# Row scores and maxima of two attention batches between the last blocks of the first FFN

### Which function is being tuned?

```python
def _L0_attn_ref(x, Wq, Wk, Wv, Wo, bo):
    ...
    left = x[..., :E // 2]
    q = (left @ Wq.T).reshape(N, S, H, Dh)
    k = (left @ Wk.T).reshape(N, S, H, Dh)
    v = (left @ Wv.T).reshape(N, S, H, Dh)
    energy = jnp.einsum('nqhd,nkhd->nqkh', q, k)
    att = jax.nn.softmax(energy / scale, axis=2)
    out = jnp.einsum('nqkh,nkhd->nqhd', att, v)
    ...
    return out @ Wo.T + bo

x = L0_attn_x      # 16 batches x 256 tokens x 128, fp32
x = x + 0.5 * ffn(_layernorm(x))    # 8 experts, the best 2 of each token, hidden 256
x = x + _L0_attn_ref(_layernorm(x), ...)     # 16 heads of 4
x = x + 0.5 * ffn(_layernorm(x))
```

### Which lines change?

Steps 0 and 1 are gone. Their 32 units of rows and maxima stand in the last eleven FFN blocks, three a block, all in PSUM bank 5; bank 4 alone takes the FFN's turned tokens in the last ten blocks, and the second matmuls use one bank from block -20 on. Batches 0 to 3 are prepared in the hooks of the blocks -20 to -1, and batches 0 to 2 loaded there. Step 2 is the first step. Batch 4 is prepared within step 3, and the batches after it in the step two before theirs, batches 5 to 7 at other units than before. GpSimd's list of gathers, sums and norms is ordered anew for the first steps.

```diff
-    TWO_BANKS = range(21, ONE - 14), range(ONE + 14, first_block(PARTS))
+
+    TWO_BANKS = range(21, ONE - 20), range(ONE + 14, first_block(PARTS))
...
+    def turned_bank(q):
+        return XT[0] if q in range(ONE - 10, ONE) else XT[q % 2]
...
-        wait(pe, xT_done, q - 1)
+        for before in [i for i in range(q) if turned_bank(i) == turned_bank(q)][-1:]:
+            pe.wait_ge(xT_done, before + 1)
         for i in range(2):
-            mm = pe.transpose(ps[:, XT[q % 2], i * P:(i + 1) * P], m["x"][:, q % XR, i, 0:P], const["ident"][:])
+            mm = pe.transpose(ps[:, turned_bank(q), i * P:(i + 1) * P], m["x"][:, q % XR, i, 0:P], const["ident"][:])
...
+            if k == 0:
+                rows(0)
...
-    def pe(pe, q, own):
+    def pe(pe, q, own, rows=nothing):
         if q in own:
-            pe_first(pe, q)
+            pe_first(pe, q, rows)
         if q + AHEAD in own:
             if some(q + AHEAD)[1] and q + AHEAD not in expert:
                 pe_experts(pe, q + AHEAD)
             pe_x(pe, q + AHEAD)
+        rows(1)
         if q - Y_LAG in own:
             pe_second(pe, q - Y_LAG)
+        rows(2)
...
+        maxima(0)
         for k in range(CH):
             dve.wait_ge(silu_done, CH * q + k + 1)
             nc.vector.scalar_tensor_tensor(out=m["act"][:, q % 2, k], in0=ps[:, q % 2 * 2 + k, SLOTS:2 * SLOTS],
                                            scalar=route["col"](part, at, CH + k), in1=m["silu"][:, q % 2, k],
                                            op0=ALU.add, op1=ALU.mult).then_inc(act_done, 1)
+            maxima(k + 1)
...
+    EARLY_ROWS = 5
...
-    BEFORE = dict(marks=-30, stats0=-15, stats1=-13, norm0=-13, xT0=-12, project0=-11, rem0=-10, piece0=-9, norm1=-10,
-                  xT1=-9, pieces0=-7, operands0=-5, project1=-4, rem1=-3, piece1=-2)
+
+    MARKS = -30
+    READY = 4
+    STATS, NORM, TURN, PROJECT = (-20, -17, -14, -9), (-18, -15, -11, -6), (-17, -14, -10, -5), (-16, -12, -7, -1)
+    REM, PIECE, OUT, OPERANDS = (-15, -11, -6), (-14, -10, -5), (-13, -9, -3), (-13, -8, -3)
+    TURN_MAX, SEND_MAX = -4, -2
+    ROWS, A_BLOCK = -11, 3
...
-        for s in range(NB + 2):
+        for s in range(2, NB + 2):
...
+    SOON = dict(moments=3, variance=4, norm=9, xT=11, project=15)
+    LATER = dict(moments=6, variance=7, norm=10, xT=12, project=15)
+    FOURTH = dict(moments=0, variance=0, norm=2, xT=4, project=6, rem=7, piece=8)
+
+    def prepared(s, name, k):
+
+        if name in ("rem", "piece"):
+            return [READY] if (s, k) == (3, FOURTH[name]) else [s + 1] if k == 0 and s + 1 != READY and valid(s + 1) else []
+        bs = [b for b in (s + 1, s + 2) if valid(b) and b >= READY and s == (3 if b == READY else b - 2)]
+        return [b for b in bs if k == (FOURTH if b == READY else LATER if b < 8 else SOON)[name]]
...
+    def row_bank(n):
+        return SA[n % len(SA)] if n >= UR * 2 else EARLY_ROWS
...
+            before = [i for i in range(max(n - len(SA), 0), n) if row_bank(i) == row_bank(n)]
+            if before:
+                wait(pe, max_done, before[-1] + 1)
...
+    def pool_first_steps(pool):
+
+        pool_piece2(pool, 3)
+        pool_gathers(pool, 4)
+        pool_combine(pool, 4)
+        pool_gathers(pool, 5)
+        pool_rstd(pool, 4)
+        pool_combine(pool, 5)
+        pool_bias(pool, 4)
+        pool_rstd(pool, 5)
+        pool_piece2(pool, 4)
+        pool_gathers(pool, 6)
+        pool_bias(pool, 5)
+        pool_gathers(pool, 7)
+        pool_combine(pool, 6)
...
+        if s + 1 == READY:
+            sp_max(sp, s - 1, (sl - 1) % 4)
         if valid(s + 1):
             sp_pieces(sp, s + 1)
...
+    def early_row(n, i):
+
+        at = (n - ROWS) * A_BLOCK + i
+        return divmod(at, UR) if ROWS <= n < 0 and at < 2 * UR else None
+
+    def pe_early_rows(pe, n, i):
+        if early_row(n, i):
+            b, k = early_row(n, i)
+            for j in range(2):
+                pe_rows(pe, b, b, k, j)
+
+    def dve_early_max(dve, n, i):
+        if early_row(n, i):
+            b, k = early_row(n, i)
+            dve_max(dve, b, k)
+            if k == UR - 1:
+                dve_m(dve, b)
+
     def pe_before(pe, n):
-        for b in range(2):
-            if n == BEFORE[f"xT{b}"]:
-                pe_xT(pe, b)
-            if n == BEFORE[f"project{b}"]:
-                pe_project(pe, b)
+        for b in range(READY):
+            if n == TURN[b]:
+                pe_xT(pe, b, b - 2, 0)
+            if n == PROJECT[b]:
+                pe_project(pe, b, b - 2, 2)
+        if n == TURN_MAX:
+            pe_mT(pe, 0)
...
+        for b in range(READY - 1):
+            if n == OUT[b]:
+                if b == 0:
+                    sp.wait_ge(kq_zeroed, 16 * NB)
+                sp_pieces(sp, b)
+            if n == OPERANDS[b]:
+                sp_operands(sp, b, b)
+        if n == SEND_MAX:
+            sp_max(sp, 0, 0)
```

More of the change, by code:

```diff
@@ L152, in macaron @@
                                gate_b=gate_b, b0=b0T, b1=b1T),
-                          (wqk, wv, wo, bo_sb), x_rows, kq_dram, ps, route, blocks, attn["before"], attn_loaded, kq_zeroed)
+                          (wqk, wv, wo, bo_sb), x_rows, kq_dram, ps, route, blocks, attn["before"], attn["rows"], attn["maxima"], attn_loaded, kq_zeroed)
         with ExitStack() as late:
@@ L680, in steps, with nothing @@
         return range(own.start - AHEAD, own.stop + Y_LAG + 1), own
+    def turned_bank(q):
+        return XT[0] if q in range(ONE - 10, ONE) else XT[q % 2]
+    def nothing(i):
+        return None
     def y_bank(q):
@@ L784, in act, with dve_act @@
             act_y(act, q - Y_LAG)
-    def dve_act(dve, q):
+    def dve_act(dve, q, maxima=nothing):
         part, at = block_part(q)
@@ L814, in dve_to, with dve @@
         nc.vector.tensor_tensor(m["weight"][:, q % IR], m["more"][:, q % 2], weights[:, :, 0], ALU.add).then_inc(to_ready, 1)
-    def dve(dve, q, own, between):
+    def dve(dve, q, own, between, maxima=nothing):
         if q in own:
-            dve_act(dve, q)
+            dve_act(dve, q, maxima)
         between(q)
@@ L974, in run_steps @@
     def run_steps(eng, step):
-        for s in range(NB + 2):
+        for s in range(2, NB + 2):
             step(eng, s, s % 4)
-    AT = dict(turned=9, xT=11, otok0=13, project=15, mT=2, otok1=6, oTs=9, out=11, values3=1, values0=5,
+    AT = dict(turned=9, otok0=13, mT=2, otok1=6, oTs=9, out=11, values3=1, values0=5,
               cols=UR + 15)
     USES = {MISC_A: ("logits", "positions", "turned", "xT", "otok0", "project"), MISC_B: ("mT", "otok1", "oTs", "out", "cols")}
-    BATCH = dict(project=2, xT=2, mT=-1, otok1=-3, oTs=-3, out=-3, otok0=-2)
+    BATCH = dict(mT=-1, otok1=-3, oTs=-3, out=-3, otok0=-2)
     ROUTE = 5
+    SOON = dict(moments=3, variance=4, norm=9, xT=11, project=15)
[6 more added lines that the diff above has]
+        return [b for b in bs if k == (FOURTH if b == READY else LATER if b < 8 else SOON)[name]]
     SEARCH = dict(logits=UR + 3, best=UR + 3, index=UR + 4, tanh=UR + 4, pick=UR + 5, weights=UR + 6, positions=UR + 8,
@@ L1002, in misc_bank @@
     def misc_bank(name, b):
-        return MISC_A if b >= 2 else MISC_B
+        return MISC_A if b >= READY else MISC_B
     def misc_uses(s, bank):
-        if s < 0:
-            return [(name, [(semaphore, s + 3)]) for name, semaphore in (("xT", xT_done), ("project", rem_done))
-                    if bank == MISC_B]
+        if s < 2:
+            if bank == MISC_A:
+                return []
+            b = s + 2
+            return [(0, [(xT_done, b + 1)])] + ([(1, [(mT_copied, 1)])] if s == 1 else []) + [(2, [(rem_done, b + 1)])]
         uses = []
         route_g = turn(s, 0)[0]
-        for name in sorted(USES[bank], key=lambda name: use_at(name, route_g) % UR):
-            if name in BATCH:
+        for name in USES[bank]:
+            if name in ("xT", "project"):
+                for k in range(UR):
+                    for b in prepared(s, name, k):
+                        uses.append((k, [(xT_done if name == "xT" else rem_done, b + 1)]))
+            elif name in BATCH:
                 b = s + BATCH[name]
-                semaphore = dict(project=rem_done, xT=xT_done, otok0=norm_done, mT=mT_copied, otok1=norm_done,
-                                 oTs=oTs_copied, out=x_updated)[name]
+                semaphore = dict(otok0=norm_done, mT=mT_copied, otok1=norm_done, oTs=oTs_copied, out=x_updated)[name]
                 value = dict(otok0=2 * b + 1, otok1=2 * b + 2).get(name, b + 1)
                 if valid(b):
-                    uses.append((name, [(semaphore, value)]))
+                    uses.append((AT[name], [(semaphore, value)]))
             else:
@@ L1023, in misc_uses, with misc_free @@
                 if u == use_at(name, g) and (name != "cols" or ends_part(GROUPS + g)):
-                    uses.append((name, route["through"](name, GROUPS + g)))
-        return uses
```

(134 more changed lines are left out.)

18 lines of the change are left out of this document (9 added, 9 removed).

### Where does the old version spend its time?

One profiled execution on the slowest core, in us unless ns is written; L12 is line 12 of the kernel. 1 busy time (PEld: TensorE's weight loads), 2 busy tenths in 40 slices (PEclk: granted clock), 3 DMA queues, 4 the chain that ended last, 5 costly groups with the idle time before them and its releaser, 6 DMA issues.

```text
span 635.1 us, 14479 instructions
## 1 busy us (share of the span) xinstructions
PE 541.5 (85%) x4465; PEld 371.1 (58%) x4465; DVE 415.1 (65%) x1578; ACT 367.1 (58%) x867; POOL 374.0 (59%) x458
## 2 busy tenths in 40 slices
PE   3439999999998888989898988999989999999940
PEld 2338888899897333434343434343336888989930
DVE  6946656523334978889898888988723674544516
ACT  2105454445553158887878787877774555556520
POOL 3778755870140766656788886635235667766640
PEclk9999999999999559999999999999996999999975
DMA  8877537585453323322323332321023556555429
GB/s 270 265 227 247 181 113 250 187 275 175 161 170 96 84 79 92 91 74 72 86 63 88 85 101 67 87 82 46 15 85 102 168 178 215 179 187 167 155 81 353
DMA packets 69546, 90.47 MB, mean 142 GB/s; under 512 B 11712, under 2 KB 49568, under 8 KB 69472
## 3 DMA queue, kind: packets, MB, share of 16 engines
q1 hardware_dynamic: 55360, 67.09, 33.7%
q0 software_dynamic: 8640, 17.97, 9.4%
q10 hardware_dynamic: 5472, 4.49, 2.2%
HBM read 35.13 MB, written 31.74 MB: 105 GB/s over the span
## 4 chain that ended last, share of the span: by engine, by line
PE 48%; DVE 15%; POOL 11%; issue 9%; DMA 6%; ACT 6%; SPq 5%; ACTq 0%; POOLq 0%; DVEq 0%
PE ps L722 19%; PE ps L736 9%; DVE attn_nm L1369 7%; PE ps L1084 5%; PE ps L1053 4%; POOL x_rows L468 3%; PE ps L711 3%; POOL attn_yg L1277 2%; ACT attn_pt L1187 2%; DMA experts_x<-x_rows 2%; POOL route_rstd L300 2%; PE ps L1124 2%; DMA attn_qa<-kq_pieces 1%; SPq L851 1%; POOL y_tokens L829 1%
## 5 line engine op out<-in xcount | busy, mean ns | idle before, releaser
L1369 DVE TENSOR_REDUCE attn_nm<-ps 128x2 f32<-128x512 f32 x256 | 166.1, 683 | 21.1 <-PE ps L1069 19.9
L468 POOL DMA_INDIRECT x_rows<-route_xn,route_rows x128 | 126.3, 986 | 79.0 <-DVE route_rows L452 43.3
L1187 ACT ACTIVATE attn_pt<-ps 128x512 f32<-128x512 f32 x256 | 145.8, 593 | 42.8 <-PE ps L1053 41.6
L722 PE MATMUL ps<-experts_xT,experts_w 128*128 128x256 f32 x680 | 168.1, 391 | 0.0
L793 DVE SCALAR_TENSOR_TENSOR experts_act<-ps,route_cols,experts_silu 128x256 f32<-128x256 f32 x170 | 81.2, 483 | 128.6 <-ACT experts_silu L757 128.0
L722 PEld LDWEIGHTS ps<-experts_xT,experts_w 128*128 128x128 f32 x680 | 124.6, 193 | 14.8
L757 ACT ACTIVATE experts_silu<-ps,route_cols 128x256 f32<-128x256 f32 x170 | 80.2, 473 | 74.3 <-PE ps L722 71.8
L1053 PE MATMUL ps<-attn_qa,attn_ka 64*128 64x256 bf16 x512 | 98.0, 280 | 12.9 <-ACT attn_pt L1187 12.5
L1069 PE MATMUL ps<-attn_ka,attn_qa 64*128 64x256 bf16 x512 | 100.2, 292 | 10.0 <-DVE attn_nm L1369 6.0
L736 PE MATMUL ps<-w_table,experts_act 128*128 x680 | 99.6, 282 | 1.0 <-ACT experts_y_tokens L769 0.7
L829 POOL DMA_INDIRECT y_tokens<-experts_y_tokens,experts_to x78 | 74.7, 958 | 36.4 <-ACT experts_y_tokens L774 19.1
(11 more groups left out here) (173 smaller groups left out, 673.7 us busy)
## 6 DMA issues: line engine op xcount, KB each, us to landing
experts_w<-w_table SPq DMA_DIRECT2D x85, 256.0 KB, 2.7
experts_x<-x_rows SPq DMA_DIRECT2D x85, 132.0 KB
y_rows<-experts_y_tokens SPq DMA_DIRECT2D x46, 128.0 KB, 1.9
attn_qa<-kq_pieces SPq DMA_DIRECT2D x32, 156.0 KB
attn_ka<-kq_pieces SPq DMA_DIRECT2D x32, 144.0 KB
x_rows<-no_rows SPq DMA_DIRECT2D x24, 132.0 KB
kq_pieces<-attn_kqp SPq DMA_DIRECT2D x32, 96.0 KB
x_rows<-route_xn,route_rows POOLq DMA_INDIRECT x128
```

The source lines that it names most:

```text
L468: nc.gpsimd.indirect_dma_start(out=x_rows[REGION_OF[group_part(g)] % 2][:, :], out_offset=to, in_=xn[:, g % RX, t, :], in_offset=None).the ...
L722: mm = pe.matmul(ps[:, q % 2 * 2 + k, w * SLOTS:(w + 1) * SLOTS], m["w"][:, q % WR, at + k * P:at + (k + 1) * P], m["xT"][:, q % 2], start ...
L1187: nc.scalar.activation(pt[:, g % 2, j, :], ps[:, SBK[h % 2], :], ACT.Exp, scale=SCALE).then_inc(exp_done, 1)
L1369: nc.vector.tensor_reduce(nm[:, qc, 2 * pair:2 * pair + 2], ps[:, SA[(UR * b + k) % len(SA)], :].rearrange("p (j t) -> p j t", t=S), AX.X, ...
```

### What were the times without the change?

| what | value |
|---|---|
| time, median of 3 (lowest to highest) | 639.17 us (638.86 to 639.57) |
| the profiled execution's own time, its span | 637.28 us, 635.1 us |
| busy share of PE, DVE, ACT, POOL | 85%, 65%, 58%, 59% |
| mean granted clock of TensorE | 0.95 |
| granted clock, 203.0 to 214.5 us; 214.5 to 230.0 us; 230 to 244 us; 244 to 258 us | 0.64; 0.50; 0.75; 1.00 |
| last second-stage matmuls of the first FFN end | 203.2 us |
| first exp of batch 0 | 230.18 us |

### Faster or slower?

Slower: a run takes 2.5% more time than it did.

| | time, us (lowest to highest) | span of the profiled execution |
|---|---|---|
| before | 639.17 (638.86 to 639.57) | 635.1 |
| changed | 655.02 (650.68 to 659.33) | 648.7 |

The changed kernel is slower: ratio 1.0248, 95% interval 1.0208 to 1.0287. So the two traces show 13.6 us of the 15.9 between the medians, and 2.3 us lie in executions without a trace. Further down, one of the four executions of the kernel with batch 4 freed (652.63 us) was in a slower state; the other three have a median of 643.74 us.

The account below looks back on a forecast made before the run. Between first FFN and attention it saw a chain of waits, not engine capacity, as the bound; first exps 8.5 us earlier, 1 us from a warm clock, 3 us lost on batch 4: net 6.5, so 632.5 us (623 to 640).

Parts of the forecast that it names:

- What leaves the path: Between first FFN and regular attention steps: 26.5 us of rows-only steps and operand wait go, the last 15.5 at half clock.
- What the rows cost in a block: In eleven FFN blocks: six row matmuls (0.82 us) and three maxima add 0.7 to 0.8 us a block, 8 in all.
- VectorE's maxima in the blocks: In the FFN blocks: three maxima at 0.62 us each; feared to delay the gating on VectorE.
- The wait for batch 0's operands: In the FFN: stores from block -13, rows in block -11, about 8.5 us store to landing; stall 5 to 6 us.
- the way to be slower: In the FFN: batch 0's stall drops the clock, maxima delay gating; 8 us more, about 641 us; slower by over 0.2%: 0.15.
- Waits for batches 1 and 2: Operand stalls for batches 1 and 2 together: about 2 us.
- Preparation of batches 2 and 3: In the FFN blocks: preparing these two batches adds about 2.5 us.
- The FFN's end: After the first FFN: first exps start near 203.2 + 8 + 2.5 + 7.5 = 221 us, 8.5 us earlier.
- Batch 4: Prepared mid-step before its rows, about 7 us ahead, where its chain needs 10 to 11: about 3 us lost.
- A warm clock in the first full step: In the first full attention step: a warm clock gives back about 1 us more.

### Why was the prediction wrong?

The forecast was 632.5 us (623 to 640), faster by 6.5; the kernel took 655.0, ratio 1.0248. The main cause: the first FFN grew by 25.8 us, about as much as the removed rows-only steps and their wait had taken (26.5 us). Of that, 16 us are the rows, which cost 1.50 us a block and not 0.7 to 0.8, and 7.5 us the wait for batch 0's operands with the half clock behind it. The removed steps had also hidden the time that batch 4 needs between the FFN's last store and its own rows, so that the step in which batch 3's rows are computed became 9.0 us longer.

With the early row matmuls in the whole array instead of a 64-row tile the kernel took 642.8 us (ratio 1.0075 to the kernel before, which took 637.4 on that chip), with batch 0 prepared two blocks earlier 641.6 (1.0060), with batch 4 freed from the FFN's output and prepared a step earlier 645.1 (1.0144), with the last two together 637.1 (0.9996, a tie with the kernel before).

- **What leaves the path** (26.5 us, the last 15.5 at the half clock): right. Rows of batches 0 and 1 were done when the FFN ended, and the first full step began at once, at 229.0 us instead of 229.74.
- **What the rows cost in a block** (0.7 to 0.8 us, 8 in all): this step failed. It took the price of a row matmul from six in a row, 0.82 us. Between FFN matmuls the three pairs cost 1.50 us a block (4.56 instead of 3.06), and for 32 units at three a block 16 us. With the early row matmuls in the whole array instead of a 64-row tile, the extra cost in a block fell to 0.62 us (3.68) at best, about what was forecast. So the matmuls were priced rightly, and the change of tile around them, 0.87 us a block, was left out.
- **VectorE's maxima in the blocks** (feared as a way to be slower): TensorE stayed the bound of the changed kernel's blocks. Once the blocks were faster, with the rows in the whole array, ten row pairs did wait for a maximum, and some blocks took up to 4.2 us.
- **The wait for batch 0's operands** (5 to 6 us): the size is right, 5.6 us, its terms less so. From store to landing took 10.2 us (165.19 to 175.39) and not 8.5, and the store began 4.7 us ahead of the rows' place (169.86); two blocks are 6.1. Its sequel, the clock at 0.50 when TensorE resumed, stood only in the way to be slower. It cost 1.9 us (5.36 instead of 3.49 us for the rest of the block), not 8.
- **Waits for batches 1 and 2** (2 us): none seen in the FFN; the first rows of batch 2 ran at 229.01, as soon as the FFN was done. Instead batch 3's operands, for which the forecast had no wait, held TensorE for 2.4 us, until 244.45.
- **Preparation of batches 2 and 3** (2.5 us): about right; the two projections are 0.82 and 1.02 us in the chain, and the transposes some 0.15 net each.
- **The FFN's end** (first exps near 221 us): 229.0 us, by 16 + 7.5 + 2.1 = 25.6 on top of 203.2; the exps began at 230.80. The miss is the rows' 8 us.
- **Batch 4** (3 us lost): the second step that failed, 9.0 us. The chain from store to landing was sized rightly (11.0 us; forecast 10 to 11), its start was not: 12.3 us into the step and not 7. The projection itself began 7.2 us into the step (251.68), and the remainder and the other pieces, on VectorE, ScalarE and GpSimd, took another 5.1 us, 1.0 of it behind batch 5's norm in GpSimd's list. The runs do not show how much of the 9 us is owed to the late FFN output and how much to the place of the preparation in the program.
- **A warm clock in the first full step** (1 us back): the clock was warm, 1.00 from 229 to 240 us (0.75 in the kernel before, 230 to 244), but the gain went into the wait for batch 3's operands, and behind it the clock was 0.50 until 247.5. From the maxima of batch 1 to those of batch 2 the changed kernel took 15.1 us, the one before 14.2.

With batch 0 earlier and batch 4 freed, but the rows still in the 64-row tile, the kernel only ties. A run that also has the rows in the whole array was not made, so it is open whether the forecast gain of 6.5 us can be had.

The lag grows further from 11.7 to 13.8 us up to batch 6. The step in which it does ran at a granted clock of 0.91 (1.00 in the kernel before), and with batch 0 prepared earlier the same step took 16.8 us at 1.00 instead of 18.3; the growth goes with the clock, but no run isolates it. The 2.3 us between the profiled executions and the medians stay open too.

### What carries over to other kernels?

Price work that is to be put between other work at the place where it will stand: here six matmuls in a 64-row tile, interrupting full-array matmuls three times a block, cost 1.50 us where they stream in 0.66. Before a stage is removed, ask what hides behind it, not only what it holds up: here two steps of rows were also the time in which the next batches were gathered, summed, cut, stored and loaded. And follow a deadline through every queue that its chain passes, in order: batch 4's pieces were stored 12.3 us into the step and not 7, since the place of an operation in one engine's program does not say when its inputs come.

### What did the runs show of the hardware?

An excursion of two matmuls to a 64-row tile and back cost 0.87/3 = 0.29 us beyond the matmuls: 0.10 on the pair and 0.17 to 0.20 on what follows, with the weight load unit idle for 0.21 us. A bf16 matmul in the whole array between fp32 ones (L747, 0.06 us in the chain) showed no such cost. TensorE waited 5.6 us in the middle of dense fp32 matmuls; its granted clock was 0.60 over 3 us of that (172 to 175) and 0.50 for about 4 us after. Behind the wait of 2.4 us in the first full step it was 0.50 for 3.1 us (244.4 to 247.5).
